# Background products of VectorE given to GpSimd in a selective scan kernel on eight cores

**Profiler page.** How to read it: one execution, slowest core, us unless ns; L and a number is a source line. 1 busy time by engine, 2 the same in 40 slices (tenths; PEclk the granted TensorE clock), 3 DMA queues, 4 the chain that set the end, 5 groups by cost and what they waited for, 6 DMA issues and landing times.

```text
span 5415.6 us, 52159 instructions; the slowest of 8 cores (5366.6 to 5415.6 us)
## 1 busy us (share of the span) xinstructions
PE 3394.2 (63%) x10672; PEld 1237.2 (23%) x10672; DVE 4861.7 (90%) x2946; ACT 2827.5 (52%) x4312; POOL 3332.0 (62%) x1596
## 2 busy tenths in 40 slices
PE   3753564743574767757648477675766766754688
PEld 2311221300221322212213122221222222211233
DVE  3169999999999899999999999999999998999933
ACT  3555767744766654444477675455444444444421
POOL 3036767677767666666676766667666666667700
PEclk9875685855685767767658577776776866766677
DMA  7653666622444443443434444344343343443415
GB/s 90 138 130 92 95 152 93 134 68 57 77 129 74 100 132 95 108 119 98 110 78 120 80 94 132 105 109 117 101 123 105 103 117 100 103 116 85 109 45 128
DMA packets 299510, 563.43 MB, mean 104 GB/s; under 512 B 60416, under 2 KB 117632, under 8 KB 298560
## 3 DMA queue, kind: packets, MB, share of 16 engines
q1 hardware_dynamic: 297920, 543.30, 41.3%
q0 software_dynamic: 1280, 16.78, 2.9%
HBM read 489.99 MB, written 103.56 MB: 110 GB/s over the span
## 4 chain that ended last, share of the span: by engine, by line
DVE 47%; issue 22%; PE 13%; ACT 11%; DMA 5%; SPq 1%; DVEq 1%; POOL 1%; ACTq 0%; POOLq 0%
DVE hb L1840 36%; DVE wb L1822 6%; ACT pa L1494 5%; PE pg L836 4%; PE pa L1003 1%; PE py L1010 1%; ACT cy L1499 1%; DMA fa<-xT 1%; PE pg L879 1%; PE pg L862 1%; DVE ba L1698 1%; PE pg L909 1%; PE py L1053 1%; POOL mb L1920 1%; DMA g_xsc<-nat 1%
## 5 line engine op out<-in xcount | busy, mean ns | idle before, releaser
L1920 POOL TENSOR_TENSOR mb<-hb,bcl 128x1024 bf16<-128x1024 f32 x1536 | 3270.9, 2130 | 1798.0 <-DVE wb L1822 1504.5
L1494 ACT ACTIVATE pa<-dtr,cols 128x1024 f32<-128x1024 f32 x1536 | 1713.2, 1116 | 1937.6 <-DVE hb L1840 1929.4
L1053 PE MATMUL py<-mb,sel 128*128 128x512 bf16 x3072 | 1214.3, 507 | 1317.7 <-POOL mb L1920 1244.0
L1840 DVE TENSOR_TENSOR_SCAN hb<-pa,cy,wb 128x1024 f32<-128x1024 f32 x768 | 1760.0, 2329 | 42.3 <-ACT pa L1494 40.4
L1840 DVE TENSOR_TENSOR_SCAN hb<-pa,wb 128x1024 f32<-128x1024 f32 x768 | 1709.2, 2268 | 47.6 <-ACT cy L1499 45.4
L1822 DVE TENSOR_TENSOR wb<-dur,bcl 128x3072 bf16<-128x3072 bf16 x512 | 932.1, 1820 | 12.3 <-DMA dur<-g_du 12.3
L1053 PEld LDWEIGHTS py<-mb,sel 128*128 128x128 bf16 x3072 | 284.7, 108 | 2179.6 <-issue 2134.9
L909 PE MATMUL pg<-ba,wst 128*128 128x512 bf16 x1536 | 478.1, 474 | 210.9 <-DVE fa L1691 152.8
L862 PE MATMUL pg<-ba,wst 128*128 128x512 bf16 x1280 | 348.2, 424 | 88.2 <-ACT fa L1358 81.6
L909 PEld LDWEIGHTS pg<-ba,wst 128*128 128x128 bf16 x1536 | 167.9, 114 | 512.8 <-issue 485.6
L922 PE MATMUL pg<-ba,wst 128*128 128x512 bf16 x768 | 236.3, 477 | 34.9 <-ACT fa L1403 34.4
(11 more groups left out here) (187 smaller groups left out, 2863.0 us busy)
## 6 DMA issues: line engine op xcount, KB each, us to landing
dtr<-g_dt SPq DMA_DIRECT2D x256, 512.0 KB
dur<-g_du SPq DMA_DIRECT2D x256, 256.0 KB
wst<-g_gu SPq DMA_DIRECT2D x112, 512.0 KB, 3.9
wst<-g_dn SPq DMA_DIRECT2D x56, 512.0 KB, 8.0
wst<-g_bcw SPq DMA_DIRECT2D x96, 256.0 KB, 4.1
fa<-x SPq DMA_DIRECT2D x32, 512.0 KB, 12.4
g_xn<-fa SPq DMA_DIRECT2D x32, 512.0 KB, 11.8
wst<-g_pw SPq DMA_DIRECT2D x64, 256.0 KB, 5.6
```

The source lines that it names most:

```text
L1053: i = t.matmul(out=sl(py, hf * 512, 512), lhsT=sl(sel, d8 * 128, 128), rhs=sl(mb, (J % 4) * TN + hf * 512, 512), start=first, stop=last, s ...
L1494: a.activation(out=sl(pa, (J % 2) * TN, TN), in_=sl(dtr, (dd % 3) * TN, TN), func=AF.Exp, scale=col(C_A + ti)).then_inc(s["exp"], 1)
L1840: v.tensor_tensor_scan(out=sl(hb, (J % 3) * TN, TN), data0=sl(pa, (J % 2) * TN, TN), data1=sl(wb, (g % 2) * 3072 + (j % 3) * TN, TN), init ...
L1920: g.tensor_tensor(out=sl(mb, (J % 4) * TN, TN), in0=sl(hb, (J % 3) * TN, TN), in1=sl(bcl, ((c % 2) * 12 + 6 + ti) * TN, TN), op=ALU.mult). ...
```

**Starting point.**

- time, median of 3 (lowest, highest): 5393.03 us (5369.57, 5396.83)
- span of the profiled execution (a further one): 5415.6 us
- spans of the 8 cores: 5366.6 to 5415.6 us
- busy: VectorE / GpSimd: 4861.7 (90%) / 3332.0 us (62%)
- busy: TensorE / ScalarE: 3394.2 (63%) / 2827.5 us (52%)
- scans (L1840), 1536: 3469.2 us
- `wb` (L1822), 512: 932.1 us, 1820 ns each
- m products (L1920), 1536: 3270.9 us, 2130 ns each
- chain that ended last: VectorE 47%, issue 22%, TensorE 13%, ScalarE 11%, GpSimd 1%
- mean granted TensorE clock, dies 0 and 1: 0.728, 0.703

**Reference program.**

```python
xn = _layernorm(x, axis=-1)
# in the recurrent block, on rmsnorm -> conv -> pw: xh, and xp = xh @ x_proj_w.T
dt = softplus(einsum('blhr,dr->blhd', dt_x, dt_proj_w) + dt_proj_b)
def step(h, inp):
    dt_t, b_t, c_t, u_t = inp
    a_bar = jnp.exp(dt_t[..., None] * A[None, :, None, :])
    h = a_bar * h + (dt_t * u_t)[..., None] * b_t[:, :, None, :]
    y_t = jnp.einsum('bhds,bhs->bhd', h, c_t)
    return (h, y_t)
_, ys = lax.scan(step, h0, xs)
x1 = residual + y @ out_proj_w.T + out_proj_b
h2 = _rmsnorm(x1, norm2_w)
s = x1 + silu(h2 @ gate_w.T) * (h2 @ up_w.T) @ down_w.T
g = silu(quantized_linear(xn, weight, bias))
x = x + s * g
```

**Patch.** For the front phases 2 to 7 GpSimd makes `du`, and for the output phases 0 to 5 it makes the final product (`F2`) and sum (`G2`). VectorE keeps `du` of the phases 0 and 1, and the product that makes `E2`, which gets a semaphore of its own, `oe`. GpSimd takes its entries once in three steps, ahead of the m product that opens a group, and so ahead of that product's wait for `wb`. Buffers are as before; ScalarE waits for the same product `F2` on the changed count.

```diff
--- before.py
+++ after.py
@@ -1399,7 +1399,7 @@
             yield DN + 7 * o // 2 + 1
             a.wait_ge(s["mm"], q + 1)
             if o >= 2:
-                a.wait_ge(s["og"], 2 * (8 * u + o - 1))
+                a.wait_ge(s["og"], 8 * u + o - 1)
             a.activation(out=FA(D2 + (o % 2) * 512), in_=bank(q), func=AF.Copy,
                          scale=0.5).then_inc(s["ev%d" % (q % 2)], 1)
             yield DN + 7 * o // 2 + 4
@@ -1665,10 +1665,15 @@
                             in0=FA(SA + (j % 2) * 512),
                             in1=FA(SR + (j % 2) * 512), op=ALU.add
                             ).then_inc(s["dt"], 1)
-            v.wait_ge(s["dt"], n + 1)
-            v.tensor_tensor(out=BA(DUS + (j % 4) * 512),
-                            in0=FA(DTS + (j % 4) * 512), in1=FA(XH + j * 512),
-                            op=ALU.mult).then_inc(s["du"], 1)
+            if u < 2:
+                make_du(v, u, j)
+
+    def make_du(e, u, j):
+        n = 8 * u + j
+        e.wait_ge(s["dt"], n + 1)
+        e.tensor_tensor(out=BA(DUS + (j % 4) * 512),
+                        in0=FA(DTS + (j % 4) * 512), in1=FA(XH + j * 512),
+                        op=ALU.mult).then_inc(s["du"], 1)
 
     def v_out(v, u):
         q0 = Q0[("O", u)]
@@ -1698,7 +1703,7 @@
             v.tensor_tensor(out=BA(MID + o * 512), in0=FA(D2 + (o % 2) * 512),
                             in1=bank(q + 1), op=ALU.mult
                             ).then_inc(s["ev%d" % ((q + 1) % 2)], 1)
-        for o in range(10):
+        for o in range(9):
             n = 8 * u + o
             if o < 8:
                 q = q0 + 41 + 2 * o
@@ -1715,30 +1720,11 @@
                 continue
             k, n = o - 1, n - 1
             yield DN + 7 * k // 2 + 8, True
-            if k < 8:
-                v.wait_ge(s["zt"], 2 * n + 2)
-                v.scalar_tensor_tensor(out=FA(E2 + (k % 2) * 512),
-                                       in0=FA(C2 + (k % 2) * 512), scalar=1.0,
-                                       in1=FA(E2 + (k % 2) * 512), op0=ALU.add,
-                                       op1=ALU.mult).then_inc(s["og"], 1)
-            if k:
-                p = (k - 1) % 2
-                v.wait_ge(s["xt_ld%d" % p], 16 * ((n - 1) // 2 + 1))
-                if n >= 3:
-                    v.wait_ge(s["o_st%d" % p], 16 * ((n - 1) // 2))
-                v.wait_ge(s["og"], 2 * n)
-                v.tensor_tensor(out=FA(G2 + p * 512), in0=FA(F2 + p * 512),
-                                in1=FA(A2 + p * 512), op=ALU.add
-                                ).then_inc(s["o_add"], 1)
-            if k < 8:
-                v.wait_ge(s["og"], 2 * n + 1)
-                done(v, q0 + 41 + 2 * k)
-                if k >= 2:
-                    v.wait_ge(s["o_add"], n - 1)
-                v.tensor_tensor(out=FA(F2 + (k % 2) * 512),
-                                in0=FA(E2 + (k % 2) * 512),
-                                in1=FA(D2 + (k % 2) * 512), op=ALU.mult
-                                ).then_inc(s["og"], 1)
+            v.wait_ge(s["zt"], 2 * n + 2)
+            v.scalar_tensor_tensor(out=FA(E2 + (k % 2) * 512),
+                                   in0=FA(C2 + (k % 2) * 512), scalar=1.0,
+                                   in1=FA(E2 + (k % 2) * 512), op0=ALU.add,
+                                   op1=ALU.mult).then_inc(s["oe"], 1)
 
     def v_tail_x1(v, h, o):
         i = 8 * h + o
@@ -1922,12 +1908,45 @@
                         in1=sl(bcl, ((c % 2) * 12 + 6 + ti) * TN, TN),
                         op=ALU.mult).then_inc(s["m"], 1)
 
+    def g_front(g, u):
+        for j in range(8):
+            yield 77 + 2 * j
+            make_du(g, u, j)
+
+    def g_out(g, u):
+        q0 = Q0[("O", u)]
+        for k in range(9):
+            yield DN + 7 * k // 2 + 8
+            n = 8 * u + k
+            if k:
+                p = (k - 1) % 2
+                g.wait_ge(s["xt_ld%d" % p], 16 * ((n - 1) // 2 + 1))
+                if n >= 3:
+                    g.wait_ge(s["o_st%d" % p], 16 * ((n - 1) // 2))
+                g.wait_ge(s["og"], n)
+                g.tensor_tensor(out=FA(G2 + p * 512), in0=FA(F2 + p * 512),
+                                in1=FA(A2 + p * 512), op=ALU.add
+                                ).then_inc(s["o_add"], 1)
+            if k < 8:
+                g.wait_ge(s["oe"], n + 1)
+                done(g, q0 + 41 + 2 * k)
+                if k >= 2:
+                    g.wait_ge(s["o_add"], n - 1)
+                g.tensor_tensor(out=FA(F2 + (k % 2) * 512),
+                                in0=FA(E2 + (k % 2) * 512),
+                                in1=FA(D2 + (k % 2) * 512), op=ALU.mult
+                                ).then_inc(s["og"], 1)
+
     def gpsimd_program(g):
         g_casts(g)
         g_expand(g)
+        bg = chain({"P": lambda u: iter(()), "F": lambda u: g_front(g, u),
+                    "O": lambda u: g_out(g, u), "T": lambda u: iter(())})
         for J in range(NT_ALL):
             if J % NJ == 0:
                 front_done(g, 2 * (J // NJ) + 2)
+            if J % 3 == 0:
+                advance(bg, J + 2)
             g_m(g, J)
             if J < NJ and J % 8 == 4:
                 g_cast(g, J // 8)
@@ -1940,7 +1959,7 @@
         "c_ld xp_ld consts half a_exp acol r_mm r_ev e_dt e_bc ew_st "
         "pw_cast op_cast gu_cast dn_cast fw_ld0 fw_ld1 wq fq_st0 fq_st1 "
         "mm ev0 ev1 ws0 ws1 ws2 ws3 x_ld0 x_ld1 a_nat vq axq xn_st "
-        "xq_st halo xh sp dt du y_ld xn_ld0 xn_ld1 sq sq_mm rms h2 th "
+        "xq_st halo xh sp dt du y_ld xn_ld0 xn_ld1 sq sq_mm rms h2 th oe "
         "xq_ld xsc_ld zt og xt_ld0 xt_ld1 o_add o_st0 o_st1 rdt0 rdt1 rdt2 "
         "rdu0 rdu1 rdu2 exp w scan cy m ymm y_ev y_st xsc_st0 xsc_st1 dt_st0 "
         "dt_st1 dt_st2 dt_st3 du_st0 du_st1 du_st2 du_st3 kd "
```

**After the run.** Run time went up by 1.4%.

The changed kernel took 5461.95 us (median of 4 runs, 5422.18 to 5477.53), against 5381.3 us for the kernel before on the same chip (4 runs, 5365.58 to 5396.83). The ratio is 1.0138, with a 95% interval of 1.0101 to 1.0175: 1.4% slower, some 74 us. The ratio is taken over all runs; the two medians stand 81 us apart.

The account below looks back on a forecast made before the run. The prediction took VectorE to bound the kernel, busy 97 to 100% of the time from 2000 to 5150 us. Its terms summed as 5393 - 99 + 40 + 10 = 5344 us, taken as 5340 us, range 5290 to 5405 us.

Parts of the forecast that it names:

- VectorE bounds the steps, and all 99 us lie on the path: 48 products at line 1669 and 48 output sums and products leave VectorE between scans, claimed to take 99 us off the path.
- GpSimd's idle time before the group's first m product holds the new work by far: 1504.5 us idle on GpSimd would hold 153 us of new operations, though VectorE forms w in that time.
- One operation on GpSimd takes 1.07 us: Each of 144 new GpSimd operations of 512 columns was put at half of 2.13 us for 1024 columns, 153 us together.
- Overlap costs 40 us: New GpSimd operations beside w were to lose 0.4 us in each of some 96 groups, 40 us of the 99.
- 10.3 us against 10.0: Per output group after the change: GpSimd's 6.4 + 2.1 us kept apart from w, 10.3 us, against VectorE's 10.0.
- ScalarE's later wait costs 10 us: ScalarE waits for a later last product before copying the next block and holds back the exponentials, 10 us more.
- The way to the slower side: All 144 operations delay w by 1.07 us, ScalarE's stall adds 24 us: 5472 us; slower by over 0.5% had chance 0.15.

Follow-up runs that it names:

- e2: Not the buffer E2, the only sense in the kept text: the changed kernel with a third buffer for ScalarE's copy from PSUM, 5381.75 us, ratio 1.0006.

**Why the prediction was wrong.**

The main cause of the measured outcome has two parts. First, the gain was eaten where it was made: VectorE lost 99 us of work and got back 112 us in the operations that it kept, as they and the new GpSimd operations hold each other up (w 932.1 to 1014.5 us, the product of `E2` 34.5 to 46.3, the dt sum 48.2 to 56.5). Second, the slowdown is mostly ScalarE's wait: its copy of the next output block needs the buffer that the last product (`F2`) reads, and this product came late, 163.3 us of waiting for 36.2 before. With a third buffer for that copy, and all products on GpSimd, the kernel took 5381.75 us, which is the time of the kernel before (ratio 1.0006, 0.9971 to 1.0040). The step of the prediction that failed is its price for these two, 40 and 10 us against a gain of 99; the runs put them at 112 and some 47 us. With these in its own sum, 5393 - 99 + 112 + 47, it comes to 5453 us.

**VectorE bounds the steps, and all 99 us lie on the path.** This held. With GpSimd's new operations cut to 16 of their 512 columns (the rest of the result left out) and the third buffer, the kernel took 5284.67 us, ratio 0.9788, and VectorE was busy 101 us less than with full width.

**GpSimd's idle time before the group's first m product holds the new work by far.** This was taken back by the prediction itself, but only in part, and that is what cost the forecast gain. Much of the 1504.5 us is time in which VectorE does what is held up beside GpSimd, w above all (932.1 us in all). I saw this for w, but counted `E2` and the dt sum as free. They are not: with GpSimd's new operations put behind its wait for w, and three buffers, the m products came late and `E2` took 2.34 us at the median for 0.72. By what may not overlap, a group of the output part needs 6.4 us of m products, two GpSimd operations of 1.26, w with 1.75 and `E2` with 0.72: 11.4 us. VectorE alone needed 11.4 us before. So this sum, an estimate, forecasts no gain at all; with the 1.07 us of the prediction for each of the two it gives 11.0 us, and the prediction, without `E2`, had 10.3.

**One operation on GpSimd takes 1.07 us.** Mis-sized: half of the m product is not what 512 columns of float32 take. Undisturbed they took 1.26 us, and in the changed kernel 1.77 (sum), 1.96 (du) and 2.24 us (last product) in the mean, their waiting beside VectorE included. 144 of them took 286 us, for an estimate of 153.

**Overlap costs 40 us.** The mechanism was right and the size was wrong: 112 us. (The prediction's own figures, 10.3 us against 10.0, give 0.3 us a group and not the 0.4 that it took.) With du alone on GpSimd, 33 us were taken off and 42 came back, and the kernel took 5384.99 us, ratio 1.0016 (0.9978 to 1.0053). The Trainium skill, page "SBUF — State Buffer", section "Who interferes with whom", says that a VectorE instruction with two inputs in SBUF contends with a GpSimd instruction that reads SBUF, and that the later one waits for the whole of the other. The traces agree to within some 0.1 us: with GpSimd's new operations behind its wait for w and a third buffer, `E2` ended in two groups about 0.55 us after the m product beside it, wherever it had begun, where one alone takes 0.66. The same kind of operation with an input in PSUM took at most 0.69 us in 96, of which 66 overlapped one of GpSimd's.

**ScalarE's later wait costs 10 us.** The mechanism was right, the size was off by five. Its wait grew by 127 us, and the move cost 1.38% with two buffers and 0.50% with three: the difference is some 47 us. Among cores at one clock (0.752 or more) it is 40 to 52 us. The prediction took the wait for a matter of the exponentials alone. The bank that ScalarE does not copy also holds up TensorE, whose products at L922 waited 86.0 us for that copy (34.4 before), and then VectorE, which waited 24.8 us for its own bank (none before).

**The way to the slower side.** It named both mechanisms, at 5472 us, and the measured 5462 us lies beside it; the range, 5290 to 5405 us, left it out. Its terms were 154 us of overlap and 24 us of ScalarE, where the runs showed 112 us and some 47. One was too large and the other too small, so that its sum came so near is in part luck.

What stays open: whether the move costs anything when both kernels have three buffers for the copy. The busy time of VectorE says 18 us (4876.8 for 4858.8) and the ratios 27 us, but their intervals (0.9971 to 1.0040 and 0.9917 to 0.9995) overlap; among cores at a clock of 0.752 or more it is some 10 us.

**What to carry to other kernels.**

Before work goes to an idle engine, ask what its idle time lies beside. If the two engines can't read SBUF at the same time, the sum that counts is the time of both on operations that exclude each other, not the busy time of the fuller one; a wait put between them only chooses which operation is held. And what leaves an engine for a slower one can come late: look for who waits for its result in order, and give that one a buffer more before the work is moved. Here that buffer was worth 80 us in the changed kernel.

**What the runs showed of the hardware.**

- Whether a VectorE operation is stretched beside GpSimd hung on where its inputs lie: with both in SBUF, w went from 1.75 up to 4.17 us and `E2` from 0.72 up to 2.36; with one in PSUM, 96 of 96 operations of 512 columns stayed within 0.69 us, 66 of them beside one of GpSimd's, and none of the 1536 scans, nearly all beside an m product, took over 2.37.
- The wait goes both ways. A last product on GpSimd took 2.77 us beside w and 1.26 alone.
- On GpSimd 512 columns of float32 took 1.26 us, a VectorE sum or product of the same size 0.69; an m product of 1024 columns into bfloat16, with one bfloat16 input, took 2.13.
